# A transformer kernel: the softmax reciprocals spread in one pass over a rounded and a lower part, and two GpSimd operations placed behind the normalised rows

**Profile.** The page is one execution under the profiler, slowest core; times in us unless marked ns, Lnnn a source line. Parts: engine busy times, 40 slices in busy tenths (PEclk is TensorE's granted clock), DMA queues, the critical chain, the costliest instruction groups (busy, mean ns, idle before and its releaser), DMA issues.

```text
span 1379.8 us, 34480 instructions
## 1 busy us (share of the span) xinstructions
PE 1254.1 (91%) x9923; PEld 1156.6 (84%) x9923; DVE 987.8 (72%) x2764; ACT 904.7 (66%) x2319; POOL 665.7 (48%) x580
## 2 busy tenths in 40 slices
PE   4886799999999999993789999999999999999996
PEld 4775699999999999992568888888888888888885
DVE  5777687798888879754387767677677777776652
ACT  3442677787778778751557776777767777667671
POOL 2776377787787778773113232332323323231222
PEclk9999999999999999996789999999999999999998
DMA  5885122211111211204966676666766667665620
GB/s 181 272 281 196 60 58 59 58 48 48 58 58 58 58 58 57 59 32 153 283 214 205 211 213 202 201 199 201 233 190 199 194 199 234 191 201 166 214 70 16
DMA packets 184708, 203.18 MB, mean 147 GB/s; under 512 B 18177, under 2 KB 172737, under 8 KB 184577
## 3 DMA queue, kind: packets, MB, share of 16 engines
q1 hardware_dynamic: 169136, 161.57, 38.2%
q10 hardware_dynamic: 9264, 23.47, 5.3%
q0 software_dynamic: 6176, 16.79, 3.5%
HBM read 155.89 MB, written 41.68 MB: 143 GB/s over the span
## 4 chain that ended last, share of the span: by engine, by line
PE 44%; issue 3%; ACT 3%; DVE 2%; DMA 1%; ACTq 1%; POOL 0%; POOLq 0%; DVEq 0%
PE ps_p L1361 8%; PE ps_s L1347 4%; PE ps_ctx L1377 4%; PE ps_s L1349 4%; PE ps_out L1475 3%; PE ps_q L1475 3%; PE ps_q L1428 2%; PE ps_q L1461 2%; PE ps_k L1461 2%; PE ps_k L1428 2%; PE ps_out L1418 2%; PE ps_q L1436 2%; ACT bias L1254 2%; PE ps_out L1398 1%; PE ps_q L1465 1%
## 5 line engine op out<-in xcount | busy, mean ns | idle before, releaser
L1254 ACT ACTIVATE bias<-bias,neg_max 128x256 f32<-128x256 f32 x512 | 255.0, 500 | 84.2 <-DVE neg_max L1584 83.5
L343 POOL TENSOR_TENSOR w_lo<-w,w_hi 128x512 fp32r<-128x512 f32 x156 | 241.6, 1569 | 0.0
L1584 DVE CUSTOM_DVE_ANT_0 bias<-ps_s,bias 128x256 f32<-128x256 f32 x512 | 194.4, 417 | 33.6 <-PE ps_s L1349 19.8
L745 DVE TENSOR_TENSOR w_lo<-w,w_hi 128x512 fp32r<-128x512 f32 x156 | 149.2, 995 | 72.1 <-ACT w_hi L423 70.4
L544 PE MATMUL ps_y<-w_hi,hidT_hi 128*128 128x256 f32 x624 | 180.4, 289 | 3.5 <-DVE token_rows L759 3.5
L531 PE MATMUL ps_h<-htokT_hi,w_hi 128*128 128x256 f32 x624 | 178.0, 285 | 3.2 <-DVE htokT_lo L750 3.2
L531 PE MATMUL ps_h<-htokT_lo,w_hi 128*128 128x256 f32 x624 | 177.6, 285 | 0.0
L531 PE MATMUL ps_h<-htokT_hi,w_lo 128*128 128x256 f32 x624 | 177.6, 285 | 0.0
L544 PE MATMUL ps_y<-w_lo,hidT_hi 128*128 128x256 f32 x624 | 177.1, 284 | 0.0
L544 PE MATMUL ps_y<-w_hi,hidT_lo 128*128 128x256 f32 x624 | 177.0, 284 | 0.0
L1198 POOL TENSOR_TENSOR act_lo<-up_f,act_hi 128x512 fp32r<-128x512 f32 x64 | 82.7, 1292 | 184.4 <-ACT act_hi L1301 184.4
(11 more groups left out here) (276 smaller groups left out, 3570.8 us busy)
## 6 DMA issues: line engine op xcount, KB each, us to landing
bias<-bias_dram SPq DMA_DIRECT2D x128, 512.0 KB, 4.2
w<-w_dram ACTq DMA_DIRECT2D x32, 512.0 KB, 5.2
xin<-dispatch SPq DMA_DIRECT2D x39, 256.0 KB, 2.7
expert_out<-token_rows SPq DMA_DIRECT2D x39, 256.0 KB, 2.2
q_stack<-q_hi_rows SPq DMA_DIRECT2D x64, 128.0 KB, 2.9
q_stack<-q_lo_rows SPq DMA_DIRECT2D x64, 128.0 KB, 2.9
k_stack<-k_hi_rows SPq DMA_DIRECT2D x60, 128.0 KB, 2.9
k_stack<-k_lo_rows SPq DMA_DIRECT2D x60, 128.0 KB, 2.8
```

Source lines behind the costliest of these rows:

```text
L343: pool.tensor_tensor(w2_part["lo"][:, k, :], w2_piece(e, k), w2_part["hi"][:, k, :].bitcast(F32), ALU.subtract).then_inc(sem("w2_split"), 1)
L745: dve.tensor_tensor(w1_part["lo"][:, k, :], w1_piece(e, k), w1_part["hi"][:, k, :].bitcast(F32), ALU.subtract).then_inc(sem("w1_split"), 1)
L1254: act.activation(head_rows(h, j), head_rows(h, j), ACT.Exp, scale=-1.0, bias=neg_max[par][:, h, j:j + 1], accum_out=total[par][:, h, j:j + ...
L1584: dve.tensor_tensor_reduce(head_rows(h, j), ps_s[h % 2][:, j * T:(j + 1) * T], head_rows(h, j), -1.0, LARGEST, ALU.add, ALU.min, neg_max[p ...
```

**Timings so far.**

| | before |
|---|---|
| median of three runs | 1383.22 us (1380.78 to 1383.97) |
| profiled execution, its own time | 1381.58 us |
| its span in the trace | 1379.8 us |
| mean granted TensorE clock | 0.976 |
| TensorE matmul busy | 1254.1 us, 91% |
| VectorE busy | 987.8 us, 72% |
| ScalarE busy | 904.7 us, 66% |
| GpSimd busy | 665.7 us, 48% |

**Computes.**

```python
def _L1_cond_ref(src, src_mask, timestep, attention_bias, ...):
    x = _ln(src) * (1.0 + scale) + shift
    q, k, v = ...                                   # 16 heads of 16 features
    scores = q @ k.T / sqrt(16) + attention_bias
    scores = where(src_mask, -inf, scores)
    probs = softmax(scores, axis=-1)
    ctx = probs @ v                                 # 256 rows x 256 features
    x = x + (ctx @ Wo + bo)
    h = _ln(x) * g2 + beta2
    return x + (_gelu2(h @ W1 + b1) @ W2 + b2)
```

**Modification.** The reciprocals are now written twice into a zeroed operand of 128 columns, at columns 0 to 15 and 32 to 47. Both copies are turned; VectorE copies all 128 turned rows into a tile of the rounded type, and then overwrites rows 32 to 47 with what the rounding dropped. The matrix of ones and zeros has its 16 rows in both places, in the rounded type, so that one product adds the rounded and the lower part. GpSimd gets a wait for the normalised rows of the sequence before, ahead of its sum `x3b` and of the mask conversion that follows it.

```diff
+SECOND = 32
-    inv = sb("inv", [P, J, H])
-    invT = sb("invT", [H, T])
+    recip = sb("recip", [P, J, H])
+    inv = sb("inv", [P, J, P])
+    invT = sb("invT", [P, T], F32R)
+    chosen_rows = sb("chosen_rows", [P, D], F32R)
...
             if exists(n - 1):
                 rsqrt(rstd2, mv2, "var2_ready", "rstd2_ready", n - 1)
+                pool.wait_ge(sem("h_rows_ready"), J * n)
                 prepare_sum(n - 1)
             if exists(n + 1):
                 take_mask(n + 1, 1 - par)
...
-                last = pe.transpose(ps_out[0:H, j * P:(j + 1) * P], inv[:, j, :], ident)
+                last = pe.transpose(ps_out[:, j * P:(j + 1) * P], inv[:, j, :], ident)
...
-                last = pe.matmul(ps_out[:, m * T:(m + 1) * T], const[0:H, SPREAD + m * P:SPREAD + (m + 1) * P], invT[:, :],
+                last = pe.matmul(ps_out[:, m * T:(m + 1) * T], chosen_rows[:, m * P:(m + 1) * P], invT[:, :],
                                  start=True, stop=True)
...
-            s.then(dve.reciprocal(inv[:].rearrange("p j h -> p h j"), total[par][:]))
-            dve.tensor_tensor(inv[:], inv[:], undefined[:].rearrange("p h j -> p j h"), ALU.add).then_inc(sem("inv_ready"), 1)
+            dve.wait_ge(sem("inv_zeroed"), 1)
+            s.then(dve.reciprocal(recip[:].rearrange("p j h -> p h j"), total[par][:]))
+            twice = [P, J, 2, H]
+            dve.tensor_tensor(inv[:, :, 0:2 * SECOND].rearrange("p j (i h) -> p j i h", i=2)[:, :, :, 0:H], spread(recip[:], twice, 2),
+                              spread(undefined[:].rearrange("p h j -> p j h"), twice, 2), ALU.add).then_inc(sem("inv_ready"), 1)
...
-            dve.tensor_copy(invT[:], ps_out[0:H, 0:T]).then_inc(sem("invT_ready"), 1)
+            dve.tensor_copy(invT[:], ps_out[:, 0:T]).then_inc(sem("invT_rounded"), 1)
+            wait_alone(dve, sem("invT_rounded"), n + 1)
+            dve.tensor_tensor(invT[SECOND:SECOND + H, :], ps_out[SECOND:SECOND + H, 0:T], invT[SECOND:SECOND + H, :].bitcast(F32),
+                              ALU.subtract).then_inc(sem("invT_ready"), 1)
...
+            dve.memset(inv[:], 0.0).then_inc(sem("inv_zeroed"), 1)
+            dve.tensor_copy(chosen_rows[:], const[:, SPREAD:SPREAD + D])
...
-    const[0:H, SPREAD:SPREAD + D] = np.kron(np.eye(H), np.ones((1, HD)))[:, ctx_rows]
+    const[0:H, SPREAD:SPREAD + D] = const[SECOND:SECOND + H, SPREAD:SPREAD + D] = np.kron(np.eye(H), np.ones((1, HD)))[:, ctx_rows]
```

**Outcome.** The kernel needs nearly the same time, 0.45% less.

The changed kernel takes 1376.6 us (median of five runs, 1374.99 to 1380.44), against 1383.22 us before. The ratio is 0.9955, 95% interval [0.9942, 0.9968]: about 6.2 us faster by the ratio of the runs, half of the 12.4 us forecast, and outside the range on the slow side. The profiled execution took 1376.6 us, with a span of 1374.8 us (1379.8 us before).

The account below looks back on a forecast made before the run. TensorE was taken to bound the kernel where the change acts. The terms -11.3 - 0.7 + 0.5 + 0.4 - 1.3 summed to -12.4 us, giving 1370.8 us, range 1366.5 to 1375.5 us.

Parts of the forecast that it names:

- the saving of the spread: On TensorE, four instructions of 1.05 us become two rounded products, allowed 0.3 us: 0.75 us saved per sequence.
- the multiplication by fifteen: On TensorE, 0.75 us saved in each steady sequence was counted as 11.3 us over fifteen.
- The delay of the reciprocals is hidden in steady sequences: VectorE's second operation and wait make turned reciprocals about 0.5 us later; hidden in steady sequences, paid only in the last.
- the slack, 2.2 us: Before the spread in a steady sequence: turned reciprocals ready at 1010.55 us, spread begun at 1012.73 us.
- The forecast's own rival: Later reciprocals and VectorE's extra 0.5 us stall TensorE some 1.1 us every sequence: 16 times 0.35 us lost, 1388 us; slower 0.02.
- 1.5 us was forecast: Last sequence: about 0.7 us saved by the spread, 0.5 us paid for later reciprocals, 1.3 us back from the rows.
- The GpSimd wait did what was said: On VectorE, normalisations fall from 1.99 to 0.73 us without the overlap; nothing credited in steady sequences, 1.3 us in the last.
- 1.3 us was forecast: In the last sequence, where TensorE waited for the normalised rows, the GpSimd wait gives 1.3 us back.
- the 0.7 and 0.5 us forecast: In the last sequence the shorter spread saves about 0.7 us and the later turned reciprocals cost 0.5 us.
- The 0.4 us forecast for the setup: Setup adds some 0.4 us once, an estimate from the copy's size.

**Why the prediction was wrong by half.**

**The main cause: TensorE's signals come late while GpSimd runs its indirect gathers, and the saving of the spread is lost in that wait.** With the gathers the change took the time from 1383.22 to 1376.6 us; with the gathers replaced by plain loads on another queue, in both kernels, it took it from 1379.67 to 1367.09 us, 12.6 us. In the traces, sequences 1 to 11 gain 6.0 us without the gathers (from 0.87 to 6.88 us between the two kernels) and lose 1.64 us with them. The changed kernel's own two traces, with the gathers and without, part by 7.5 us there (from 2.03 to 9.49 us). With the gathers the weighing's signal is 1.6 to 2.8 us late in 13 steps; without them no signal is over 0.05 us late. The late signals hold up ScalarE's copy of `ctx`, ScalarE takes its list in order, and so the exponentials of head 3 and TensorE's turn of them wait. When the gathers were made to begin only after ScalarE's copies of `ctx`, the weighing's signal was in time and the projection's was late instead, by 0.9 to 2.1 us, and the time was 1379.84 us.

**The saving of the spread was sized rightly, where nothing took it back.** The prediction put 0.75 us per sequence on it. Without gathers nine sequences show 0.81 to 0.83 us, and the two products add 0.24 us to TensorE's sequence of work, where four took 1.05 us. The step that failed is the multiplication by fifteen: it took a saving in one stretch of TensorE to reach the end in every sequence. With the gathers it was there in three of the fifteen, and the fifteen together gained 0.7 us in the traces, where 11.3 us was forecast.

**"The delay of the reciprocals is hidden in steady sequences" held in most steps and failed in four.** The prediction read the slack, 2.2 us, from one sequence in the middle of a turn of the loop, whose body holds two steps. In the steps that open a turn VectorE starts only after some 2.4 us in which nothing that the profile shows held it, and there its second operation of 0.42 us and the wait before it take back 0.6 to 0.9 us of the gain even without gathers, 3 us in all. The forecast's own rival, VectorE's extra half microsecond ahead of the next minimum, was true in those steps and too large in size: it was priced at a loss in all sixteen. The 12.6 us measured without gathers lies near the 12.4 us forecast only by luck: in those traces the fifteen sequences gave 8.1 us, and the last one 4.4 us where 1.5 us was forecast. Most of that came with the granted clock, which stood at 0.61 to 0.71 from 1345 to 1365 us in the kernel before and, in the changed one, at 0.66 from 1345 to 1350 us and at 1.00 behind that.

**The GpSimd wait did what was said.** The two normalisations fell from 1.99 to 0.74 us in a steady sequence, and nothing came of it there: from the end of the turned rows to the turn of head 7's probabilities it is 1.74 us in both kernels. In the last sequence they fell from 1.67 to 0.73 us, 0.9 us where 1.3 us was forecast. With the spread's part alone the kernel took 1377.8 us against 1376.6 us for the whole change, a difference within the spread of the runs. The Trainium skill (SBUF - State Buffer, section "SBUF: two separate sides") says that VectorE and GpSimd share a pair of SBUF ports that one of them holds for its whole instruction; the trace agrees, since the same two operations take 1.99 us beside the sum and 0.74 us without it.

**The last sequence gained 3.3 us, not 1.5, and 2.2 us of that is the clock.** The shorter spread saved 0.63 us there and VectorE's second operation cost 0.50 us, close to the 0.7 and 0.5 us forecast; the rows gave 0.9 us. The rest is the granted clock: the weighing took 1.07 us instead of 1.94 us, the projection 2.95 us at 1.00 instead of 4.65 us at 0.61, and 0.3 us went back when the clock fell to 0.50 in the feed-forward. The forecast had no term for the clock. So 2.2 of the 5.0 us between the two traces come from the clock, which no step of the forecast gives: by luck they hide a part of what the steady sequences lost. The 0.4 us forecast for the setup can't be told from the 2 us by which the two traces differ ahead of the change's work.

**What stays open** is whether the kernel before really escapes, and if so, why. Its one trace has the same gathers at the same place and no late signal. But that trace differs from the others ahead of any change: in the first 140 us, where all the kernels run the same code, beside other indirect transfers of GpSimd, the seven other traces lack 187 to 209 signal records of TensorE, ScalarE and VectorE, and this one lacks four at most. So it isn't shown that the signals of the kernel before are in time in its other executions. The medians leave room for late ones: those of the two kernels lie 6.6 us apart, these two traces 5.0 us; and without the gathers the kernel before took 6.8 us less, of which its traces place 2.5 us, ahead of the transformer.

If it does escape, a rounded product isn't the reason: with one of its two f32 products left out, its signals were late by 1.1 to 2.5 us. The place of the weighing against the gathers isn't either: with the rounded products issued four times the weighing ended where it used to, and its signal was late by up to 2.5 us. What the old kernel alone had is a stretch of 1.05 us with only four matmul instructions right before the weighing's 16. That too many signals or records in a short time pile up while a gather is prepared would fit all of these runs. The five traces with late signals also lack 50 to 118 signal records in their 13 steps with gathers, and the two with plain loads lack none in the transformer. But the pile-up is argued and not shown, and a part of the profiler, whose records are lost there, can't be ruled out: every timed run has a span from a profile beside it. The edit without gathers also moved the loads to another queue and fixed their rows, so it names the indirect gathers on GpSimd, and not which part of them.

**What to carry to other kernels.**

A saving on the engine that bounds a steady stage is worth its length only if the signals behind it come as early as before; look at the consumer's start behind the shortened stretch, and at a wait whose releaser the profile can't name. Read the slack of a moved operation in each kind of step, and above all in the one that opens a turn of a loop, not in one step from the middle. Where an engine prepares indirect gathers, replace them once by plain loads, in the kernels of both sides: that shows what the change is worth without them. Before a trace serves as the one that shows no fault, count its records against the others, in a part that no change touches.

**What was not expected of the hardware.**

TensorE's semaphore signals, 0.01 to 0.05 us behind the modelled end in all other places of the transformer, came up to 2.8 us late beside GpSimd's gathers in the changed kernel (3.1 us with the spread's part of the change alone), while the products behind them started at their usual distances, and then several came 0.06 to 0.1 us apart. In the same steps signal records of three engines are missing from the trace. The restart of VectorE at the loop's turn cost it 2.4 to 2.7 us each time, in both kernels; the sequences that open a turn took 0.3 us more even before the change, and without the gathers they still gave back most of the saving.
